# A two-layer graph network: in the first four blocks of the attention layer, the gathers of columns 8 to 15 wait for the rows of columns 0 to 7

**Profiler page.** The page is one execution under the profiler, slowest core; times in us unless marked ns, Lnnn a source line. Parts: engine busy times, 40 slices in busy tenths (PEclk is TensorE's granted clock), DMA queues, the critical chain, the costliest instruction groups (busy, mean ns, idle before and its releaser), DMA issues.

```text
span 3132.2 us, 39002 instructions
## 1 busy us (share of the span) xinstructions
PE 2386.9 (76%) x13639; PEld 1819.3 (58%) x13639; DVE 1532.6 (49%) x4440; ACT 1177.4 (38%) x2153; POOL 2261.1 (72%) x2314
## 2 busy tenths in 40 slices
PE   0799999999999947776666667766676667766666
PEld 0476777777777735555555555555555555555555
DVE  6788888888888623333333333333333333333333
ACT  2455555555555422222222222222222222222222
POOL 6777777777777347777777777777777777777774
PEclk9899999999999968888888888888888888888888
DMA  6244454444444333333333333333333333333332
GB/s 156 60 124 137 131 147 129 128 133 134 134 134 134 104 107 109 111 110 110 111 111 110 110 111 111 110 110 110 110 110 111 111 110 110 111 111 110 111 111 69
DMA packets 191636, 361.06 MB, mean 115 GB/s; under 512 B 60786, under 2 KB 123806, under 8 KB 185172
## 3 DMA queue, kind: packets, MB, share of 16 engines
q0 software_dynamic: 108256, 273.15, 31.4%
q1 hardware_dynamic: 76679, 82.09, 7.8%
q10 hardware_dynamic: 6508, 3.33, 0.5%
HBM read 291.13 MB, written 67.30 MB: 114 GB/s over the span
## 4 chain that ended last, share of the span: by engine, by line
POOL 50%; PE 28%; issue 16%; DVE 2%; ACT 2%; ACTq 1%; DMA 0%; POOLq 0%; SPq 0%; DVEq 0%
POOL ring L673 47%; PE banks L731 11%; PE banks L724 3%; PE banks L756 3%; PE banks L794 2%; PE banks L799 1%; PE banks L803 1%; PE banks L809 1%; PE banks L812 1%; ACT picks L1039 1%; POOL ring L625 1%; POOL ring L668 1%; PE banks L743 1%; PE banks L786 1%; PE banks L780 1%
## 5 line engine op out<-in xcount | busy, mean ns | idle before, releaser
L673 POOL DMA_INDIRECT ring<-kv_table,src_n x1563 | 1489.5, 953 | 476.4 <-issue 476.4
L922 PE MATMUL banks<-identf,ring 128*128 128x128 f32 x1568 | 294.6, 350 | 598.8 <-DMA ring<-kv_table,src_n 598.2
L1554 DVE COPY sums<-banks 128x512 f32<-128x512 f32 x392 | 260.9, 689 | 839.0 <-PE banks L937 837.2
L922 PEld LDWEIGHTS banks<-identf,ring 128*128 128x128 f32 x1568 | 242.6, 183 | 623.2 <-DMA ring<-kv_table,src_n 620.1
L668 POOL DMA_INDIRECT ring<-x_part_rows,work x462 | 476.3, 1031 | 175.9 <-issue 126.5
L1039 ACT ACTIVATE picks<-banks 128x343 bf16<-128x343 f32 x882 | 444.9, 515 | 390.4 <-PE banks L724 371.0
L731 PE MATMUL banks<-sums,picks 128*126 128x385 bf16 x2401 | 575.0, 330 | 6.7 <-ACT picks L1039 1.7
L1129 ACT ACTIVATE work<-banks,negmax 128x2048 f32<-128x2048 f32 x98 | 192.9, 1968 | 793.9 <-DVE negmax L1505 767.3
L1137 ACT ACTIVATE work<-banks 128x512 f32<-128x512 f32 x392 | 221.7, 593 | 600.4 <-PE banks L922 600.4
L1502 DVE TENSOR_REDUCE largest<-banks 128x1 f32<-128x2048 f32 x98 | 224.6, 2292 | 365.2 <-PE banks L907 365.2
L944 PEld LDWEIGHTS banks<-ring,sums 128*128 128x128 f32 x3136 | 365.5, 192 | 47.8 <-issue 46.4
(11 more groups left out here) (271 smaller groups left out, 2265.0 us busy)
## 6 DMA issues: line engine op xcount, KB each, us to landing
kv_table<-ring SPq DMA_DIRECT2D x49, 1024.0 KB
ring<-kv_table,src_n POOLq DMA_INDIRECT x1563, 2.8
ring<-x_part_rows,work POOLq DMA_INDIRECT x462
x_part_rows<-sums SPq DMA_DIRECT2D x7, 675.5 KB, 4.5
src_n<-x_part_rows,work POOLq DMA_INDIRECT x224
sums<-x_rows SPq DMA_DIRECT2D x51, 64.0 KB, 2.0
x_rows<-ring SPq DMA_DIRECT2D x49, 64.0 KB
queries_t<-q_tile SPq DMA_DIRECT2D x49, 64.0 KB
```

What stands on the lines that cost most here:

```text
L673: pool.indirect_dma_start(kv_ring[u][:, j, :], None, table, bass.IndirectOffsetOnAxis(ap=of, axis=0)).then_inc(l1_rows[2 * u + j // RUN], 16)
L922: tr = pe.transpose(bank[KEY_BANK[g]][:, j * P:(j + 1) * P], kv_ring[k.u][:, g * 4 + j, 0:D], identf[:, :])
L1554: dve.tensor_copy(prob[:, g * 4:(g + 1) * 4, :].rearrange("p a b -> p (a b)"), bank[PROB_BANK[g]]).then_inc(prob_copied, 1)
```

**Starting point.**

- median of 3 runs: 3132.03 us (3131.91 to 3132.2)
- profiled execution, its own time: 3134.0 us
- its span: 3132.2 us
- mean granted TensorE clock: 0.886 of full speed
- PE busy: 2386.9 us (76%)
- POOL busy: 2261.1 us (72%)
- DVE busy: 1532.6 us (49%)
- ACT busy: 1177.4 us (38%)
- chain that ended last, its largest line: POOL ring L673, 47%
- gathers of the second layer: start from 1133.7 to 3098.3 us

**Reference program.**

```
# layer 0: mean of the neighbours, one linear layer, relu
neigh_sum = segment_sum(x[src], dst)
neigh_agg = where(deg > 0, neigh_sum / max(deg, 1), x)
x = layernorm(x + relu(concat([x, neigh_agg]) @ W.T + b))

# layer 1: attention over the edges, with typed nodes and edges
Q, K, V = (type_matmul(x, W, node_type) for W in (W_Q, W_K, W_V))
k_t = type_matmul(K[src], W_edge, edge_type)
scores = sum(Q[dst] * k_t, -1) / sqrt(128) * mu[edge_type]
attn = sparse_softmax(scores, dst)
out = segment_sum(V[src] * attn, dst)
x = layernorm(x + out)
```

**Change tried.**

`RUN` is 8 and `SLOTS1` is 3. In blocks 0 to 3, ahead of the gather of column 8, GpSimd waits until the block's first eight gathers have landed. For block 3, the second filling of slot 0, the count waited for is twice as high. Later blocks are as before.

```
+PACED = 4
...
                 if b >= SLOTS1:
                     pool.wait_ge(values_ps, b - SLOTS1 + 1)
                 for j in range(min(COLS, NCOLS - b * COLS)):
+                    if j == RUN and b < PACED:
+                        pool.wait_ge(l1_rows[2 * (b % SLOTS1)], (b // SLOTS1 + 1) * 16 * RUN)
                     gather(b % SLOTS1, j, key_idx[:, b * COLS + j:b * COLS + j + 1])
```

**Predicted.** The prediction took GpSimd's queue of 1563 second-layer gathers to bound the kernel. Four pauses of 1.81 us add 7.2 us to 3132.0 us, giving 3139.3 us, between 3138.0 and 3141.0 us.

**Effect.** The edit hardly moved the run time (+0.23%).

The changed kernel takes 3140.90 us, the median of 24 runs, against 3133.35 us for the kernel before, also 24 runs. The ratio is 1.0023, with a 95% interval of 1.0017 to 1.0029. That is slower, by 5 to 9 us by the interval; the forecast was +7.2 us. The interval doesn't say whether the slowdown is over or under 0.2%.

The account below looks back on a forecast made before the run.

Parts of the forecast that it names:

- its sum: Whole kernel: 3132.0 us before plus 7.2 us for four pauses in the second layer's gathers gives 3139.3 us.
- the starting value: The 3132.0 us taken as the time of the kernel before, to which the 7.2 us were added.
- GpSimd sets the pace and has no slack: Second layer: 1563 gathers start 1.26 us apart, nothing but the 0.30 us gap before any, so no pause can hide.
- Nothing makes the pause good: Second layer: TensorE, idle for 598 us waiting for rows, can't hand time back to GpSimd.
- A pause costs the landing of the last gather, plus GpSimd's restart, less the usual spacing: Blocks 0 to 3: column 8 starts 3.07 us after column 7 instead of 1.26 us, 1.81 us for each pause.
- The way to no slower time: Blocks 0 to 3: 1.5 us a pause gives 3138.0 us, just inside 0.2%; chance of within 0.2% 0.13.
- The chain of waits enters its end through the last gather of the last full block: End of the second layer: the chain enters through that gather's landing, so a late gather is a late end.

**Why the prediction was right.**

No step of its sum failed: 7.2 us more were forecast and 7.55 us lie between the medians. That they agree to 0.35 us is in part luck, since the interval of the difference runs from 5 to 9 us; what bears the sum out is the queue of gathers itself. The time of 3140.90 us lies only 0.1 us inside the forecast's range of 3138.0 to 3141.0 us. It is 1.6 us over the 3139.3 us forecast, and 1.3 us of that are the starting value: the sum began at 3132.0 us, the median of three runs, and 24 runs of the same kernel have a median of 3133.35 us. Whether the slowdown is over 0.2%, to which a chance of 0.85 was given, the interval of 0.17% to 0.29% leaves open.

The main cause is shown: GpSimd issues the second layer's 1563 gathers one after the other, that queue is the layer's pace, and each of the four added waits holds it until the gather just issued has landed. In the changed kernel's trace the four steps take 3.00, 2.98, 3.07 and 3.00 us instead of 1.26 us, 7.0 us in all.

- **GpSimd sets the pace and has no slack.** Right. Before the change no gather waited for anything but the usual 0.30 us. With the wait in all 98 blocks instead of four the kernel took 3307.26 us, 175.4 us over the kernel before, and the 98 pauses account for 175.0 us of it. Each counts in full, in the first blocks as later.
- **Nothing makes the pause good.** Right. Behind each pause the gathers go on at 1.26 us, and TensorE only waits longer: with all 98 pauses its wait for the rows grew by 179 us.
- **A pause costs the landing of the last gather, plus GpSimd's restart, less the usual spacing: 2.8 + 0.27 - 1.26 = 1.81 us.** Right within 0.1 us. In the changed kernel the four landings took 2.72 to 2.81 us and GpSimd started again 0.26 us after each, 1.75 us on average; over all 98 blocks 1.79 us. The landing time of the transfers before the change and the restart time of the first layer's gathers both carried over. The Trainium skill, DMA: Bandwidth & Descriptors, section "Anatomy of one DMA — SWDGE (gpsimd) path", gives about 2.0 us fixed and the bytes at 436 GB/s for a DMA issued by GpSimd. For the 128 x 1 KB of one gather that would be an estimate of 2.3 us; the trace shows 2.72 to 2.81 us at the four waits and decides.
- **Only the part of the landing that isn't covered by further gathers is paid.** This was not said, but it lies in the subtraction of 1.26 us, and it held for more than one gather. With the wait one column later, in all blocks, the price was 51 us instead of 175 us, and a wait held GpSimd 0.53 us beyond the usual gap. With the wait two columns later, in all blocks, no price could be told (ratio 1.0006 to the kernel before, 0.9996 to 1.0015), and 95 of the 98 waits left no idle time.
- **The way to no slower time: a landing after 2.7 us and a restart 0.04 us behind it, 1.5 us a pause.** It didn't come. TensorE does start 0.04 us after its rows land; GpSimd took 0.26 us.
- **The chain of waits enters its end through the last gather of the last full block.** True of the traces before and after the change, but close to a tie. In a second profile of the kernel before it went through the very last gather (start at 3102.68 us, landed 3.04 us later). Both are gathers of the same queue, so a pause moves either.

The profiles alone would have said 8.8 us. Of that, 6.67 us lie between the first and the last gather, 2.30 us are a first layer that ended later, which is scatter, and -0.2 us the work behind the last gather. The kernel before, unchanged, had its first gather at 1133.7 us in one profile and at 1137.9 us in another. The medians of 24 runs each don't rest on one such pair.

**What to carry to other kernels.**

Where one engine issues a long row of transfers and nothing else stands before them, its queue is the pace, and a wait put into it costs the landing time plus the restart, less the time that the issues still allowed would have taken. Move the wait back by as many issues as the landing and the restart last and it should cost nothing: here they take 3.04 us, the next gathers would have started 1.26, 2.51 and 3.77 us after the last one waited for, and behind two more gathers the wait was free. To size such a cost from two profiles, measure from the first instruction of the stage to its last, since the stages ahead of it can scatter by as much as the effect.

**What the runs showed of the hardware.**

- GpSimd starts a gather 0.26 us after the landing that it waited for, about as after a wait for TensorE in the first layer (0.27 us), whereas TensorE starts 0.04 us after the same kind of landing.
- A wait that is already met doesn't lengthen the 0.30 us between two gathers: 95 of 98 such waits left no idle time.
- The first layer's end varied by 5.8 us over six profiled executions (first gather of the second layer at 1132.1 to 1137.9 us), the second layer's length without effective pauses by 0.7 us (1964.6 to 1965.3 us from the first gather to the last). The part behind the last gather varied by 1.4 us (32.5 to 33.9 us over the six). So most of the scatter of these executions comes from the first layer; its cause was not tried.
